# A decoder layer in float32: the vector work of the projection's last four tiles goes from GpSimd to VectorE

**Profiler page.** How to read it: one execution, slowest core, us unless ns; L and a number is a source line. 1 busy time by engine, 2 the same in 40 slices (tenths; PEclk the granted TensorE clock), 3 DMA queues, 4 the chain that set the end, 5 groups by cost and what they waited for, 6 DMA issues and landing times. The chain is left out here.

```text
span 1918.6 us, 28023 instructions
## 1 busy us (share of the span) xinstructions
PE 1787.7 (93%) x10057; PEld 1378.5 (72%) x10057; DVE 1325.8 (69%) x2329; ACT 1027.8 (54%) x1909; POOL 875.8 (46%) x810
## 2 busy tenths in 40 slices
PE   5899987999999999998994899999999999999997
PEld 4688864555555555545662799999999999989996
DVE  7699835556656566544896886777777778777774
ACT  5555543565555555653754323665565566555653
POOL 3378787666666666533230123333433334333332
PEclk9899997999999999999997899999999999999998
DMA  6155655344334433325875724879888989988984
GB/s 213 43 177 170 202 165 148 76 89 102 84 78 99 91 91 79 81 71 194 312 255 184 212 43 105 262 239 286 265 243 270 277 235 275 264 249 244 272 255 82
DMA packets 169866, 339.68 MB, mean 177 GB/s; under 512 B 22432, under 2 KB 75424, under 8 KB 160096
## 3 DMA queue, kind: packets, MB, share of 16 engines
q1 hardware_dynamic: 143424, 280.09, 46.0%
q0 software_dynamic: 25600, 57.70, 14.6%
q10 hardware_dynamic: 704, 0.10, 0.0%
HBM read 240.32 MB, written 95.19 MB: 175 GB/s over the span
## 5 line engine op out<-in xcount | busy, mean ns | idle before, releaser
L863 DVE TENSOR_REDUCE c_mx<-c_unit 128x2 f32<-128x832 f32 x256 | 253.1, 1020 | 209.9 <-PE c_unit L1025 209.1
L947 ACT ACTIVATE c_e<-c_ps 128x512 f32<-128x512 f32 x416 | 244.8, 602 | 237.5 <-PE c_ps L1039 210.6
L1651 DVE TENSOR_TENSOR f_w_low<-f_raw,f_w_high 128x704 fp32r<-128x704 f32 x256 | 225.4, 927 | 58.1 <-ACT f_w_high L1780 58.1
L832 POOL TENSOR_TENSOR c_es<-c_e 128x512 f32<-128x512 f32 x128 | 167.6, 1334 | 160.9 <-ACT c_e L947 160.9
L1618 POOL DMA_INDIRECT out<-f_y,f_row_at x64 | 114.5, 1789 | 267.6 <-DMA out<-f_y,f_row_at 123.7
L115 POOL DMA_INDIRECT ahead_rows<-kv_scratch,ahead_rowidx x208 | 198.4, 954 | 58.3 <-issue 55.6
L1780 ACT CAST f_w_high<-f_raw 128x704 fp32r<-128x704 f32 x256 | 185.4, 783 | 55.7 <-PE f_up L1856 55.6
L1800 ACT ACTIVATE f_silu<-f_up 128x352 f32<-128x352 f32 x128 | 59.4, 464 | 201.4 <-PE f_up L1856 201.4
L1856 PE MATMUL f_up<-f_sup_high,f_xs_high 128*128 128x352 f32 x512 | 129.3, 334 | 20.1 <-DVE f_sup_low L1641 15.4
L1656 DVE TENSOR_TENSOR f_w_low<-f_raw,f_w_high 128x512 fp32r<-128x512 f32 (+1 forms) x192 | 132.2, 707 | 21.8 <-ACT f_w_high L1788 21.6
L1618 POOL DMA_INDIRECT out<-f_z,f_token_at x32 | 52.7, 1646 | 184.0 <-DMA out<-f_y,f_row_at 129.3
(11 more groups left out here) (243 smaller groups left out, 4583.6 us busy)
## 6 DMA issues: line engine op xcount, KB each, us to landing
f_raw<-w SPq DMA_DIRECT2D x64, 1408.0 KB, 6.8
f_raw<-w SPq DMA_DIRECT2D x64, 512.0 KB
kv_scratch<-b_kvrow SPq DMA_DIRECT2D x32, 512.0 KB, 2.7
f_raw<-w SPq DMA_DIRECT2D x64, 192.0 KB
qh_scratch<-b_qh SPq DMA_DIRECT2D x32, 256.0 KB, 2.6
ql_scratch<-b_ql SPq DMA_DIRECT2D x32, 256.0 KB, 2.3
ahead_q<-qh_scratch SPq DMA_DIRECT2D x32, 256.0 KB, 4.2
c_q<-qh_scratch SPq DMA_DIRECT2D x32, 256.0 KB, 4.6
```

Source lines behind the costliest of these rows:

```text
L832: nc.gpsimd.tensor_tensor(es[:, u, j], e[:, u, j], e[:, u, 4 + j], ALU.add).then_inc(added, 1)
L863: nc.vector.tensor_reduce(mx[:, h, 2 * m:2 * m + 2, j], unit_of("scores", g, h, p)[:, :, 0:SLOTS], AX_X, ALU.max).then_inc(s1_read, 1)
L947: nc.scalar.activation(e[:, tt % 2, n], ps[at % 2][:], ACT.Exp, scale=SCALE).then_inc(exp_done, 1)
L1651: nc.vector.tensor_tensor(w13[1][:, at], raw13[:, r % 2, k], w13[0][:, at].bitcast(F32), ALU.subtract).then_inc(w13_low, 1)
```

**Timings so far.**

- median of 3 runs: 1933.72 us (1927.38 to 1935.34)
- the profiled execution: 1920.4 us, span 1918.6 us
- TensorE busy over the span: 1787.7 us (93%)
- VectorE: 1325.8 us (69%)
- ScalarE: 1027.8 us (54%)
- GpSimd: 875.8 us (46%)
- projection's end (last instruction on GpSimd): 291.4 us from the start of the span

**Task.**

```python
q = (h @ Wq + bq).reshape(b, s, 16, 32).transpose(0, 2, 1, 3)
k = (h @ Wk + bk).reshape(b, s, 8, 32).transpose(0, 2, 1, 3)
v = (h @ Wv + bv).reshape(b, s, 8, 32).transpose(0, 2, 1, 3)
q = q * cos + rotate_half(q) * sin
k = k * cos + rotate_half(k) * sin
# routing picks 409 keys per head; attention over these keys, softmax, Wo
```

**Change tried.** For tiles 28 to 31 VectorE multiplies the keys by cosines and sines and makes their low part; for tiles 30 and 31 it also rotates queries and keys. GpSimd keeps the rotations of tiles 28 and 29, and all gathers. Waits on the previous count are added where the work goes over to another engine. After the last projection TensorE turns tiles 30 and 31 one after the other and subtracts then, where before it turned, subtracted, turned, subtracted; ScalarE copies the low part of tile 30's queries after the high parts of tile 31. The helper functions were nested in GpSimd's program and now take the engine as an argument.

```diff
@@ -372,6 +372,7 @@
     PER = HALF // P
     KEYS_FREE, OVER_FREE = 3 * PER, 5 * PER
     MERGE = TILES - 7
+    KEYS_BY_VECTOR, TURNS_BY_VECTOR = MERGE + 3, TILES - 2
     GATHERS = {MERGE + 2: (0, 3), MERGE + 3: (3, 6), MERGE + 4: (6, 9), MERGE + 5: (9, 12), MERGE + 6: (12, 13)}
     with ExitStack() as ctx:
         used = []
@@ -419,6 +420,46 @@
         kv = t["kv"].rearrange("(n p h) c -> n p h c", p=P, h=KV_HEADS)
         heads = lambda a: a.rearrange("p (h c) -> p h c", c=DH)
 
+        def rotate(engine, n, cols, done):
+            u = n % 2
+            for a, b in ((0, DH // 2), (DH // 2, 0)):
+                engine.tensor_tensor(heads(rot[:, u, cols])[:, :, a:a + DH // 2], heads(qkc[:, u, cols])[:, :, a:a + DH // 2],
+                                     heads(qks[:, u, cols])[:, :, b:b + DH // 2], ALU.add).then_inc(done, 1)
+
+        def rotate_q(waiter, engine, n):
+            waiter.wait_ge(q_multiplied, 2 * n + 2)
+            if n >= 2:
+                waiter.wait_ge(turned, n - 1)
+            if n == TURNS_BY_VECTOR:
+                waiter.wait_ge(q_rotated, 2 * n)
+            rotate(engine, n, slice(0, D), q_rotated)
+
+        def multiply_k(waiter, engine, n):
+            u, j = n % 2, n % (S // P)
+            waiter.wait_ge(kv_copied, n + 1)
+            if n >= 2:
+                waiter.wait_ge(k_rotated, 2 * n - 2)
+            if n == KEYS_BY_VECTOR:
+                waiter.wait_ge(k_multiplied, 2 * n)
+            for part, to in enumerate((qkc, qks)):
+                engine.tensor_tensor(heads(to[:, u, D:QK]), kvrow[:, u, :, 2 * DH:3 * DH], cs[:, j, part:part + 1, :].broadcast_to([P, KV_HEADS, DH]), ALU.mult).then_inc(k_multiplied, 1)
+
+        def rotate_k(waiter, engine, n):
+            waiter.wait_ge(k_multiplied, 2 * n + 2)
+            if n >= 2:
+                waiter.wait_ge(kl_done, n - 1)
+            if n == TURNS_BY_VECTOR:
+                waiter.wait_ge(k_rotated, 2 * n)
+            rotate(engine, n, slice(D, QK), k_rotated)
+
+        def low_k(waiter, engine, n):
+            u = n % 2
+            waiter.wait_ge(kh_done, n + 1)
+            if n == KEYS_BY_VECTOR:
+                waiter.wait_ge(kl_done, n)
+            engine.tensor_tensor(kvrow[:, u, :, 2 * DH:3 * DH].bitcast(F32R), heads(rot[:, u, D:QK]),
+                                 kvrow[:, u, :, 0:DH], ALU.subtract).then_inc(kl_done, 1)
+
         @block.sync
         def _(sp):
             def store(n):
@@ -509,6 +550,16 @@
                     nc.vector.tensor_scalar(keyf[:, 0:TOPK], early_key[:], float(KV_HEADS), base[:, 0:1], ALU.mult, ALU.add).then_inc(kept, 1)
                     dve.wait_ge(kept, 1)
                     nc.vector.tensor_copy(keyf[:, TOPK:], keyf[:, TOPK - 1:TOPK].broadcast_to([ROWS, LISTED - TOPK])).then_inc(kept, 1)
+                if n >= TURNS_BY_VECTOR:
+                    rotate_q(dve, nc.vector, n)
+                if n > KEYS_BY_VECTOR:
+                    low_k(dve, nc.vector, n - 1)
+                if n >= KEYS_BY_VECTOR:
+                    multiply_k(dve, nc.vector, n)
+                if n >= TURNS_BY_VECTOR:
+                    rotate_k(dve, nc.vector, n)
+                if n == TILES - 1:
+                    low_k(dve, nc.vector, n)
                 if n == MERGE + 2:
 
                     dve.wait_ge(key_turned, 1)
@@ -573,51 +624,22 @@
                     low_q(n - 2)
                 copy_kv(n)
             high_q(TILES - 2)
-            low_q(TILES - 2)
             high_q(TILES - 1)
             high_k(TILES - 1)
+            low_q(TILES - 2)
             low_q(TILES - 1)
 
         @block.gpsimd
         def _(pool):
-            def rotate(n, cols, done):
-                u = n % 2
-                for a, b in ((0, DH // 2), (DH // 2, 0)):
-                    nc.gpsimd.tensor_tensor(heads(rot[:, u, cols])[:, :, a:a + DH // 2], heads(qkc[:, u, cols])[:, :, a:a + DH // 2],
-                                            heads(qks[:, u, cols])[:, :, b:b + DH // 2], ALU.add).then_inc(done, 1)
-
-            def rotate_q(n):
-                pool.wait_ge(q_multiplied, 2 * n + 2)
-                if n >= 2:
-                    pool.wait_ge(turned, n - 1)
-                rotate(n, slice(0, D), q_rotated)
-
-            def multiply_k(n):
-                u, j = n % 2, n % (S // P)
-                pool.wait_ge(kv_copied, n + 1)
-                if n >= 2:
-                    pool.wait_ge(k_rotated, 2 * n - 2)
-                for part, to in enumerate((qkc, qks)):
-                    nc.gpsimd.tensor_tensor(heads(to[:, u, D:QK]), kvrow[:, u, :, 2 * DH:3 * DH], cs[:, j, part:part + 1, :].broadcast_to([P, KV_HEADS, DH]), ALU.mult).then_inc(k_multiplied, 1)
-
-            def rotate_k(n):
-                pool.wait_ge(k_multiplied, 2 * n + 2)
-                if n >= 2:
-                    pool.wait_ge(kl_done, n - 1)
-                rotate(n, slice(D, QK), k_rotated)
-
-            def low_k(n):
-                u = n % 2
-                pool.wait_ge(kh_done, n + 1)
-                nc.gpsimd.tensor_tensor(kvrow[:, u, :, 2 * DH:3 * DH].bitcast(F32R), heads(rot[:, u, D:QK]),
-                                        kvrow[:, u, :, 0:DH], ALU.subtract).then_inc(kl_done, 1)
-
             for n in range(TILES):
-                rotate_q(n)
-                if n:
-                    low_k(n - 1)
-                multiply_k(n)
-                rotate_k(n)
+                if n < TURNS_BY_VECTOR:
+                    rotate_q(pool, nc.gpsimd, n)
+                if 1 <= n <= KEYS_BY_VECTOR:
+                    low_k(pool, nc.gpsimd, n - 1)
+                if n < KEYS_BY_VECTOR:
+                    multiply_k(pool, nc.gpsimd, n)
+                if n < TURNS_BY_VECTOR:
+                    rotate_k(pool, nc.gpsimd, n)
                 if n == KEYS_FREE:
 
                     pool.wait_ge(kv_projected, KEYS_FREE)
@@ -629,7 +651,6 @@
                         pool.wait_ge(kv_stored[u], 16 * (S // P // 2))
                 for piece in range(*GATHERS.get(n, (0, 0))):
                     ahead.gather(nc, t, 0, piece)
-            low_k(TILES - 1)
 
         @block.tensor
         def _(pe):
@@ -676,8 +697,8 @@
                         nc.tensor.transpose(pk[:, c * ROWS:(c + 1) * ROWS], keyf[:, c * P:(c + 1) * P], ident[0:ROWS, 0:ROWS])
                     nc.tensor.transpose(pk[0:DH, ahead.FULL * ROWS:(ahead.FULL + 1) * ROWS], keyf[:, ahead.FULL * P:], ident[0:ROWS, 0:ROWS]).then_inc(key_turned, 1)
             turn(TILES - 2)
+            turn(TILES - 1)
             subtract_high(TILES - 2)
-            turn(TILES - 1)
             subtract_high(TILES - 1)
     return used
 
```

**Outcome.** Run time went down by 0.61%.

The changed kernel takes 1920.01 us (median of 6 runs, 1915.25 to 1924.22) against 1933.53 us for the kernel before in the same comparison (6 runs, 1927.38 to 1939.78). The ratio is 0.9939, 95% interval 0.9919 to 0.9960: about 12 us faster. (The two medians lie 13.5 us apart; what follows goes by the ratio, 11.8 us, with an interval of 7.7 to 15.7.)

What follows compares the result with a forecast made beforehand. The prediction took GpSimd to bound the end of the projection. An earlier end by 9 to 10 us and about 1 us of clock made 1933.7 - 10.5 = about 1923 us, range 1915 to 1930.

Steps and rivals of the forecast that it cites:

- GpSimd bounds the end, while TensorE and VectorE wait: End of the projection: TensorE's last keys ready at 275.7 us, VectorE's queries at 273.8, GpSimd's last instruction at 291.40.
- The parts that the prediction names for the 8.03 us: GpSimd, between rotations of tiles 30 and 31: queries 1.4, low part and both multiplications 0.7 each, key rotation 0.9, gathers 3.8.
- VectorE does 256 columns in 0.35 to 0.45 us, and under 3 us for a whole tile: VectorE, idle after 273.8 us: estimated from 0.68 us for 128x512; the whole tile means the added work.
- The path then runs over the copy of the last keys to 277.3 us: After the last projection at 275.7 us: key copy 277.3, keys rotated 278.8, high query copy about 280, end 281.5 to 282.5.
- The next stage shifts whole by what the engines gain, 9 to 10 us: Barrier after the projection: the engines' end moves from 291.4 to 281.5 to 282.5 us, and the next stage with it.
- A shorter idle time of TensorE gives about 1 us of clock back: TensorE around the stage boundary: granted clock 0.53 to 0.62 after idle time; shorter idle time may return about 1 us.
- VectorE and GpSimd slow each other, and TensorE stalls: Tiles 29 to 31: mutual slowing, or VectorE blocking on key copies, loses 10 us or more, giving 1936 us; slower 0.04.

**Why the prediction was right.**

The main cause of the measured gain (1920.0 us against 1933.5, ratio 0.9939, interval 0.9919 to 0.9960) is that GpSimd no longer ends the projection. From the start of the last projecting matmul to the first matmul of attention, the gap, it took 18.94 us and now takes 9.09: 9.85 us less, of a measured 12 with 4 us of uncertainty either way. When GpSimd, in the changed kernel, also filled a buffer with zeros seven times behind its last work (10 us in all), the gap was 17.33 us and the ratio 0.9969; with fourteen fillings it was 27.42 us and the ratio 1.0027, slower than the kernel before.

Point by point:

- GpSimd bounds the end, while TensorE and VectorE wait: right. With only the key multiplications and the low part moved to VectorE, the distance between the rotations of the last two tiles on GpSimd fell from 8.03 to 5.90 us and the gap by 6.81 us; moving the rotations of the last two tiles as well gave the other 3.0. (The parts that the prediction names for the 8.03 us add up to 8.2; the three gathers take 3.5 us and not 3.8.)
- VectorE does 256 columns in 0.35 to 0.45 us, and under 3 us for a whole tile: right for the last tiles. A multiplication or low part took 0.42 to 0.43 us, where GpSimd took 0.71 to 0.74, and all the added work of tile 31 took 2.6 us. In tile 28, where GpSimd's rotation ran beside it, one multiplication took 0.99 us. The Trainium skill's page "GPSIMD Engine Reference", section "Engine selection", says that GpSimd is about twice as slow for operations with two inputs; here the ratio is 1.7.
- The path then runs over the copy of the last keys to 277.3 us, a wait of the last high query copy for a store of tile 29 to about 280, and ends at 281.5 to 282.5: the right path, a little faster than forecast. Since the changed execution came to its last projecting matmul 0.60 us later, the times are counted from that matmul's start. The copy ended 1.72 us after it (2.0 forecast), the wait 3.76 (4.7), and the last low copy 5.83 (6.2 to 7.2).
- The next stage shifts whole by what the engines gain, 9 to 10 us: the sum held (9.85), but one step was missing from it, and two small misses cancelled. SyncE still has to issue the last stores, and attention starts 0.98 to 1.00 us after its last issue, in every kernel without fillings. The engines gained 10.30 us and SyncE gave 0.44 back: the reordering of the last turns, subtractions and copies puts the store of tile 30's low queries directly ahead of the last tile's three, and those three then take 0.45, 0.45 and 1.27 us to issue where they took 0.33, 0.43 and 0.93. With the change but the old order the gap was 8.34 us, 0.75 shorter still, so the reordering was no part of the gain; alone on the kernel before it gave 19.14 us for 18.94 and a ratio of 0.9991 (0.9972 to 1.0010).
- A shorter idle time of TensorE gives about 1 us of clock back: not shown. The granted clock still fell from 1.00 to 0.50 (2.4 to 1.2 GHz) after the projection's last matmuls, with TensorE idle for less time. It was 0.50 in attention's first 20 us and 1.00 only 30 us into it; in the kernel before it was also 1.00 for good only 30 us into attention. From attention's first matmul to its first store the changed kernel took 71.04 us in the profiled execution and the kernel before 70.05. In all eight profiled executions this stretch took 70.05 to 72.50 us, in no order that follows the gap: 72.13 us behind the longest gap, 71.92 behind one of the shortest.
- On the other side, VectorE and GpSimd slow each other, and TensorE stalls: the first half happened, the second not. TensorE needed 192.2 us from the first to the last of the high-part key matmuls, where it had needed 192.4. (The 1936 us forecast for this case do not follow from 10 us lost: 1923 and 10 are 1933.)

The forecast of 1923 us took 10.5 us off; 12 were measured. The step that was mis-sized is the clock's 1 us, which no trace bears out: without it the forecast's own sum is 9.5 us, and the gap gave 9.85. What the comparison shows above these 9.85 us lies within its uncertainty. That 10.5 lies closer to the measured 12 than 9.5 is therefore no merit of the clock's term. A steady small extra of a few us from elsewhere is not excluded: every variant came out 1.5 to 7 us below what its gap gives. Its cause is open.

**What to carry to other kernels.**

When a stage ends at a barrier, look for the engine that is still working through its queue while the others wait: work can be moved from it to one that is idle. Then measure from its last work to the first of the next stage; what stands in between here was the queue of SyncE. Follow the chain to the last DMA issue: a copy made early lets its store be issued during a wait and not behind the last tile (with the old order of the last copies the gap was 0.75 us shorter). When the effect is half a per cent, two profiled executions can show the wrong sign as wholes, while the stretch between two fixed instructions repeated closely: 9.09 and 9.07 us in two executions of the changed kernel, whose attention differed by 4 us.

**What the runs showed of the hardware.**

Identical attention code ran in 581.4 to 597.9 us in eight profiled executions; the time rose with the number of its 16 groups that took 36.2 us or more instead of 34.9, from none to nine. TensorE's waits for VectorE's `c_wide` went from 1.1 to 11.8 us in total. What puts a group in the slower rhythm was not found.

VectorE and GpSimd did slow each other where both were at work. In the changed kernel VectorE's cast of the picked rows and GpSimd's key rotation of tile 28 overlap (lines from a timeline of each engine):

```profile
262.12 2.20 DVE L535 CAST ahead_kt<-b_pick_rows 32x2560 fp32r<-32x2560 f32 x1
```

```profile
262.51 2.12 POOL L426 TENSOR_TENSOR b_rot<-b_qkc,b_qks 128x128 f32<-128x128 f32 x2
```

The cast of the tile before took 1.49 us, and the two rotations take 0.87 to 0.88 us in the kernel before. The change did not bring this in: in the kernel before, one of GpSimd's key multiplications beside the same cast took 2.06 us, where the others of the last tiles took 0.71 to 0.74.

```profile
261.51 1.59 DVE L494 CAST ahead_kt<-b_pick_rows 32x2560 fp32r<-32x2560 f32 x1
```

```profile
261.64 2.06 POOL L601 TENSOR_TENSOR b_qkc<-b_kvrow,cs 128x256 f32<-128x256 f32 x1
```

The gather that ran beside the first cast took 1.96 us in both kernels. The Trainium skill's page "SBUF — State Buffer", section "Who interferes with whom", says that the two engines share a pair of ports, that a cast may take it whole for its duration, and that VectorE operations with two inputs from SBUF collide with GpSimd's reads; the lengthened pair and the lengthened gather agree. Beside VectorE's multiplications the gathers kept to 0.94 to 0.99 us. In the changed kernel GpSimd only gathers after tile 29, so this could cost the last tile nothing; in tile 30 VectorE's rotation of the queries, beside GpSimd's last rotation, took 1.17 us and not 0.76.
